# Quadratic attention product made in the second pass, stacked high and low parts, shared expert inside the routing tails

### What is the reference?

```
x = x + ln(attn(ln(x)))            # x: (2, 4096, 256)
x = x + ln(ffn(ln(x)))

attn: x = ln(x); qk = silu(x Wqk); v = silu(x Wv)            # v: 512 wide
      qq, lq, qkk, lk = rope(qk * gamma + beta)              # four heads of 64
      at   = relu(qq qkk^T / 64 + bias)^2                    # in groups of 64 rows
      quad = at v
      lin  = lq (sum over the sequence of lk^T v) / n
      out  = ln((silu(x Wg) * (quad + lin)) Wo)
ffn:  scores = softmax(x wg); best 4 groups of 8, best 4 of 32 experts
      each expert takes its first 1280 tokens, w1, w3, silu, w2, weighted
      y = sum over experts;  z = (silu(x sw1) * (x sw3)) sw2;  out = y + z
```

### Which lines change?

The first pass now keeps the values `vt` and the squared scores `at` of a whole batch on chip, and `weigh` and its copies to `qo_all` are gone. In the second pass `mix` accumulates the quadratic product into the bank of the linear product, instead of adding `qo_all` by an identity matmul or on VectorE. High and low parts of the linear keys are stacked in one operand (`pb`), those of the linear queries in `lq`, and the doubled sum in `kvd`, so that three matmuls become two. The copy `yo` of the output projection is gone: statistics and first normalisation read banks 4 and 5. Finally 28 of the 32 shared chunks move from the last loop into the tails of the second pass, four in each step of the first batch's tail and three in each of the second's; banks and loads are rearranged for this.

```diff
-        qo_all = sb("qo_all", [P, KH, S], F32, cA)
-        lqh, lql = sb("lqh", [P, S], F32R, cA), sb("lql", [P, S], F32R, cA)
+        vt = sb("vt", [P, NB * TB, H], F32, cA)
+        at = sb("at", [P, S], F32, cA)
+        lq = sb("lq", [P, S], F32R, cA)
...
+        TAIL = ((4, 4, 4, 4), (3, 3, 3, 3))
+        NTAIL = tuple(sum(t) for t in TAIL)
...
 # TensorE, first pass
                 def add_kv(g, t):
                     pe.wait_ge(d_vl, g * TB + (t + 1))
-                    three(bank[7][:, :], pbh[:, t, :], pbl[:, t, :], vh[:, t, :], vl[:, t, :], False, False, True) \
-                        .then_inc(p_kv, 1)
+                    nc.tensor.matmul(bank[7][:, :], pb[:, t, :], vh[:, t, :], start=False, stop=False, skip_group_check=True)
+                    nc.tensor.matmul(bank[7][0:QK, :], pb[:, t, 0:QK], vl[:, t, :], start=False, stop=False,
+                                     skip_group_check=True).then_inc(p_kv, 1)
...
                 def body(g, m, has_prev, ahead):
-                    if has_prev:
-                        pe.wait_ge(a_u, g + 1)
-                        weigh(g - 1)
                     pe.wait_ge(d_xl, g * KD + KD)
...
 # TensorE, second pass, mix
-                    adds = c in PE_ADDS
-                    ins = three(bank[2 + c % 2][:, :], kvh[:, c * P:(c + 1) * P], kvl[:, c * P:(c + 1) * P],
-                                lqh[:, cols(m)], lql[:, cols(m)], True, not adds)
-                    if adds:
-                        ins = nc.tensor.matmul(bank[2 + c % 2][:, :], ident, qo_all[:, c, cols(m)], start=False, stop=True)
+                    mix_ = bank[2 + c % 2]
+                    nc.tensor.matmul(mix_[:, :], kvd[:, c * P:(c + 1) * P], lq[:, cols(m)], start=True, stop=False,
+                                     skip_group_check=True)
+                    nc.tensor.matmul(mix_[:, :], kvl[:, c * P:(c + 1) * P], lq[:, cols(m)], start=False, stop=False,
+                                     skip_group_check=True)
+                    for t in range(TB):
+                        ins = nc.tensor.matmul(mix_[:, t * P:(t + 1) * P], vt[:, m * TB + t, c * P:(c + 1) * P],
+                                               at[:, m * BLK + t * P:m * BLK + (t + 1) * P], start=False, stop=(t == TB - 1),
+                                               skip_group_check=True)
                     ins.then_inc(p_lo, 1)
...
 # TensorE, second pass, wo_
                     pe.wait_ge(d_og, g * KH + KH)
                     if has_prev:
-                        pe.wait_ge(a_yo, g * 2)
+                        pe.wait_ge(a_n1, g)
...
 # TensorE, second pass, one step
+                    if m == NB:
+                        n = shared_of(b, m)[0]
+                        turn_e(n, 0, xs[n % GC], lambda: shared_in(n))
+                    for n in shared_of(b, m)[:2]:
+                        shared(n, b)
                     if on[0]:
                         for c in range(1, KH):
                             mix(g, c, m, on[1])
                         wo_(g, 0, on[1])
                         wo_(g, 1, on[1])
                     if on[3]:
                         turn_xf(g - 3, on[4])
+                    for n in shared_of(b, m)[2:3]:
+                        shared(n, b)
                     if on[4]:
-                        count(g - 4, on[0])
+                        count(g - 4, on[3])
+                    for n in shared_of(b, m)[3:]:
+                        shared(n, b)
...
+            def shared(n, b):
+                first, q = shared_of(b, NB)[0], n % 2
+                def arrived():
+                    shared_in(n + 1)
+                    pe.wait_ge(d_el, n + 1)
+                if n < last_shared(b):
+                    turn_e(n + 1, 0, xs[(n + 1) % GC], arrived)
+                if n == first:
+                    pe.wait_ge(d_wl, b + 1)
+                if n == first + 1:
+                    pe.wait_ge(a_n1, (b + 1) * NB)
+                up(n, q, 0, (1 + 3 * q, 2 + 3 * q), n < first + 2)
+                if n > first:
+                    down(n - 1, 1 - q, 0, 3, lambda: pe.wait_ge(a_eo, n - 1) if n > 1 else None)
...
 # ScalarE, second pass, one step (after roots; norm of rowb, yn, then:)
-                        norm(yb, yo, rs_b, nm_b, 0, a_n1)
+                        norm(yb, wo_out, rs_b, nm_b, 0, a_n1)
                     if on[3]:
                         turn(g - 3, on[4])
-                    if on[0]:
-                        if on[1]:
-                            act.wait_ge(a_n1, g)
-                        for h in range(2):
-                            act.wait_ge(p_wo, g * 2 + (h + 1))
-                            nc.scalar.activation(yo[:, 2 * h:2 * h + 2, :],
-                                                 bank[4 + h][:, :].rearrange("p (t d) -> p t d", t=2), ACT.Copy) \
-                                .then_inc(a_yo, 1)
+                    for n in shared_of(b, m)[2:]:
+                        shared(n, b)
...
 # VectorE, second pass, gated and one step
-                    if c not in PE_ADDS:
-                        nc.vector.tensor_tensor(mixed[:, :], both, qo_all[:, c, cols(m)], ALU.add).then_inc(d_mix, 1)
...
                     if on[1]:
-                        dve.wait_ge(a_yo, g * 2)
-                        stats(Own(dve, o_s1, g - 1), lambda t: yo[:, t, :], st_1, mv_b[:, 0:TB, :], TB, d_st1)
+                        dve.wait_ge(p_wo, g * 2)
+                        stats(Own(dve, o_s1, g - 1), wo_out, st_1, mv_b[:, 0:TB, :], TB, d_st1)
...
 # last loop
-            for n in range(NC):
+            for n in range(sum(NTAIL), NC):
```

More of the change, by code:

```diff
@@ L34, in build_program @@
     ROW = blank.shape[1]
[L35 removed]
+    TOP = 1 << 18
     HUGE = 3.0e38
@@ L178, in build_program @@
         hl = [sb(f"hl{i}", [P, KD, CH * P], F32R, c3) for i in range(2)]
+        xg = [sb(f"xg{i}", [P, CH, ROW], F32, c3) for i in range(NXB)]
         sx = [sb(f"sx{i}", [P, CH, 2], I32, c3) for i in range(NXB)]
@@ L211, in build_program @@
         g_w2 = sem("g_w2")
[L212 to L215, removed]
+        a_gs, a_root, a_n1, a_n2, a_n3, a_xft, a_exp = (sem(n) for n in (
+            "a_gs", "a_root", "a_n1", "a_n2", "a_n3", "a_xft", "a_exp"))
+        d_lql, d_og, d_st1, d_st2, d_st3, d_inv, d_x2, d_lg, d_hit, d_rec = (sem(n) for n in (
+            "d_lql", "d_og", "d_st1", "d_st2", "d_st3", "d_inv", "d_x2", "d_lg", "d_hit", "d_rec"))
         o_s1, o_s2, o_s3, o_inv, o_wb, o_rt, o_wt, o_fin = (sem(n) for n in (
@@ L268, in build_program, with shared_of, last_shared @@
         LAG = 4
-        PE_ADDS = (1, 3)
+        TAIL = ((4, 4, 4, 4), (3, 3, 3, 3))
+        NTAIL = tuple(sum(t) for t in TAIL)
+        def shared_of(b, m):
+            i = m - NB
+            first = sum(NTAIL[:b]) + sum(TAIL[b][:i])
+            return list(range(first, first + TAIL[b][i])) if i >= 0 else []
+        def last_shared(b):
+            return sum(NTAIL[:b + 1]) - 1
         def blocks_b(b, body):
@@ L353, in pass_a, with load_w, load_c, store_z @@
                 settled(sp)
+            def load_w(parts):
+                for j, w in enumerate(parts):
+                    sp.dma_start(wld[:, j], w.rearrange("(k p) n -> p k n", p=P)).then_inc(ld_w, 16)
+            def load_c(n):
+                sp.dma_start(xs[n % GC][:, :, :], xf_d[n * CH * P:(n + 1) * CH * P, :].rearrange("(p t) d -> p t d", t=CH)) \
+                  .then_inc(ld_c[n % GC], 16)
+            def store_z(n):
+                sp.wait_ge(a_eo, n + 1)
+                sp.dma_start(y_d[n * CH * P:(n + 1) * CH * P, :].rearrange("(p t) d -> p t d", t=CH), ez[n % GC][:, :, :]) \
+                  .then_inc(st_z[n % GC], 16)
             def pass_b(b):
@@ L370, in body @@
                             load_x(xb, g - 1, ld_xb)
+                    if m == NB - 1:
+                        sp.wait_ge(p_lo, (b + 1) * (NB * KH))
+                        load_w((sw1, sw3, sw2))
+                        for n in range(shared_of(b, NB)[0], shared_of(b, NB)[0] + GC):
+                            sp.wait_ge(st_xf[n // 2 % NRB], 16 * (n // 2 // NRB + 1))
+                            load_c(n)
+                    for n in shared_of(b, m):
+                        ahead = n + GC
+                        if ahead <= last_shared(b):
+                            sp.wait_ge(p_et, n + 1)
+                            sp.wait_ge(st_xf[ahead // 2 % NRB], 16 * (ahead // 2 // NRB + 1))
+                            load_c(ahead)
+                        if n > shared_of(b, NB)[0]:
+                            store_z(n - 1)
                 blocks_b(b, body)
+                store_z(last_shared(b))
                 sp.wait_ge(st_x2, (b + 1) * (16 * NB))
@@ L375, in pass_b @@
                     sp.wait_ge(st_xf[q], 16 * len(range(q, (b + 1) * NB, NRB)))
+                if b + 1 < NBATCH:
+                    for q in range(GC):
+                        sp.wait_ge(st_z[q], 16 * len(range(q, NTAIL[0], GC)))
                 settled(sp)
```

(168 more changed lines are left out.)

231 lines of the change are left out of this document (81 added, 150 removed).

### What did one profiled run look like?

One profiled execution on the slowest core, in us unless ns is written; L12 is line 12 of the kernel. 1 busy time (PEld: TensorE's weight loads), 2 busy tenths in 40 slices (PEclk: granted clock), 3 DMA queues, 4 the chain that ended last, 5 costly groups with the idle time before them and its releaser, 6 DMA issues. The chain is left out here.

```text
span 2049.7 us, 31606 instructions
## 1 busy us (share of the span) xinstructions
PE 1623.1 (79%) x11452; PEld 1500.0 (73%) x11452; DVE 1106.1 (54%) x3175; ACT 1021.8 (50%) x1872; POOL 1024.3 (50%) x741
## 2 busy tenths in 40 slices
PE   4777859983177989994259999999999999999900
PEld 3666747773156777773259999999999999999900
DVE  4635515677344753676524445555555555555556
ACT  2454415555144654664234455555555655555533
POOL 1523301377645531188740026666666666666644
PEclk9888979995578999996579999999999999999955
DMA  4587852455322122353233358778888788877764
GB/s 140 192 267 239 292 198 83 135 173 181 110 78 94 72 78 67 118 172 123 90 130 113 111 163 162 159 157 162 181 169 162 159 161 168 174 161 159 125 174 173
DMA packets 174121, 308.77 MB, mean 151 GB/s; under 512 B 20425, under 2 KB 121718, under 8 KB 172944
## 3 DMA queue, kind: packets, MB, share of 16 engines
q1 hardware_dynamic: 109056, 216.54, 33.2%
q0 software_dynamic: 62976, 88.23, 22.9%
q10 hardware_dynamic: 1936, 2.00, 0.3%
HBM read 183.60 MB, written 178.85 MB: 177 GB/s over the span
## 5 line engine op out<-in xcount | busy, mean ns | idle before, releaser
L572 POOL DMA_INDIRECT y_d<-eo,sx x320 | 503.0, 1572 | 394.8 <-ACT eo L795 218.3
L1275 PE MATMUL bank<-eh,wh 128*128 128x256 f32 x1536 | 446.1, 290 | 0.0
L1277 PE MATMUL bank<-eh,wl 128*128 128x256 f32 x1536 | 430.3, 280 | 0.0
L1276 PE MATMUL bank<-el,wh 128*128 128x256 f32 x1536 | 429.8, 280 | 0.0
L467 POOL DMA_INDIRECT xe_d<-row,dsti x256 | 268.9, 1050 | 88.2 <-issue 81.1
L1276 PEld LDWEIGHTS bank<-el,wh 128*128 128x128 f32 x1536 | 289.8, 189 | 0.0
L1275 PEld LDWEIGHTS bank<-eh,wh 128*128 128x128 f32 x1536 | 289.7, 189 | 0.0
L1277 PEld LDWEIGHTS bank<-eh,wl 128*128 128x128 f32 x1536 | 289.1, 188 | 0.0
L1201 DVE TENSOR_TENSOR hf<-bank,sa 128x512 f32<-128x512 f32 x192 | 132.6, 691 | 198.1 <-ACT sa L770 198.1
L770 ACT ACTIVATE sa<-bank 128x512 f32<-128x512 f32 x192 | 114.8, 598 | 230.3 <-PE bank L1277 230.3
L1276 PE MATMUL bank<-wl,hh 128*128 128x256 f32 x768 | 217.3, 283 | 0.0
(11 more groups left out here) (220 smaller groups left out, 3475.5 us busy)
## 6 DMA issues: line engine op xcount, KB each, us to landing
xe_d<-in_blank SPq DMA_DIRECT2D x32, 1445.0 KB, 15.9
xg<-xe_d SPq DMA_DIRECT2D x160, 289.0 KB, 3.2
wld<-in_w SPq DMA_DIRECT2D x96, 256.0 KB, 5.1
xa<-in_x SPq DMA_DIRECT2D x16, 512.0 KB, 3.8
xh_d<-xh SPq DMA_DIRECT2D x16, 512.0 KB, 3.5
xl_d<-xl SPq DMA_DIRECT2D x16, 512.0 KB, 3.0
xh<-xh_d POOLq DMA_DIRECT2D x16, 512.0 KB, 4.0
xl<-xl_d POOLq DMA_DIRECT2D x16, 512.0 KB, 4.8
```

Source lines behind the costliest of these rows:

```text
L572: pool.indirect_dma_start(y_d, bass.IndirectOffsetOnAxis(ap=sx[buf][:, t, 0:1], axis=0), eo[buf][:, t, :], None, bounds_check=NT + CAP - 1 ...
L1275: nc.tensor.matmul(dst_, ah, bh, start=start, stop=False, **kw)
L1276: nc.tensor.matmul(dst_, ah, bl, start=False, stop=False, **kw)
L1277: return nc.tensor.matmul(dst_, al, bh, start=False, stop=stop, **kw)
```

### How fast was the old version?

| | |
|---|---|
| median of three runs | 2046.82 us |
| profiled execution | 2051.52 us, span 2049.7 us |
| TensorE matmul busy | 1623.1 us (79%) |
| VectorE busy | 1106.1 us (54%) |
| ScalarE busy | 1021.8 us (50%) |
| GpSimd busy | 1024.3 us (50%) |
| mean granted clock of TensorE | 0.892 |

### What was predicted before the run?

Stages have different limits, so it added by stage: -131 +20 +30 -52 +150, near +17 us. With the wait put lower it came out slightly faster: 2030 us, range 1965 to 2100.

### Did it help?

The edit cost 6.7% of the run time.

The changed kernel takes 2186.95 us, the median of four runs (2185.32 to 2188.68), against 2047.19 us before: a ratio of 1.0675, 95% interval 1.0646 to 1.0704. It is 140 us slower. The profiled execution took 2185.32 us, with a span of 2183.5 us and a mean granted clock of 0.859.

The account below looks back on a forecast made before the run.

Parts of the forecast that it names:

- The step that failed first: Second passes: projection's wait for the normalisation, about 150 us in all, put lower since clock and overlaps may spare a third.
- The second step: First passes: quadratic product and one of three key-value matmuls leave; 32 us, 15 us and 5 us at the ends saved.
- The third step: Last loop: 28 of 32 shared chunks leave, about 131 us saved; about 20 us shown comes back, 30 in first tail.
- The first tail: First batch's routing tail: with 16 shared chunks it becomes about 30 us longer, at 25 to 29 us a step.
- The second pass with the quadratic product in it: Second pass: the quadratic product costs there roughly what dropping the identity add saved.
- the wait at its full price: Second passes: steps go from some 28 to 39 us, early blocks less; about 75 us a batch, 150 in all.
- the other side: Whole kernel: projection's wait costs its full price and TensorE's clock falls in the gaps, 2075 us; chance of slower 0.40.

### Why was the prediction wrong?

I forecast a slightly faster kernel, 2030 us within 1965 to 2100; it took 2186.95.

**The main cause: the output projection waits for the normalisation of the block before.** The change drops the copy of the projection's result, so the statistics and the first normalisation read the two banks that the next projection writes. TensorE then waits up to 12.8 us in each block but the first, 150.5 us in all, and the stretch from first to last projection grows from 165 and 158 us to 239 us in both batches, 155.5 us together. It is shown from both sides: with this one part made in the kernel before, the time went from 2048.5 to 2181.1 us; with the copy alone put back in the changed kernel, it fell from 2187.0 to 2067.1 us.

**The step that failed first: taking a third off a wait that was priced about right.** The prediction read the chain of statistics, root and three normalisations from the timeline, and priced the wait at 150 us for both batches. Then it took 34 us of that off, because "the clock and overlaps may spare a third of it", and so came out faster. Little was spared: the wait made in the kernel before lengthened the two stretches by 142 us, and the copy put back in the changed kernel shortened them by 132. No work was left to overlap it: TensorE takes its work in order, and the transposes and counts of the same step stand behind the projection. And the clock went the other way: over the second batch's stretch it was granted 0.99 before and 0.84 after, and the first projection tile after a wait takes 3.59 us instead of 1.89, TensorE having just been idle for 12.81 us. The page "TensorE: Matmul & The Clock Gate" of the Trainium skill (Part 1) says that the gate lets through half or all of the pulses, by how busy the array has recently been; by that rule a wait costs its own length and slow matmuls behind it, and the two tile times, nearly one to two, agree.

**The second step: taking matmuls out did not shorten the first passes.** The prediction saw TensorE busy 18.4 us of 20 there and took 52 us off the two first passes for the matmuls that leave. Measured: 5.6 us less in the first batch, 11.6 us more in the second. A busy share near one hid a chain from query projection to silu on ScalarE, heads on GpSimd, rotation on VectorE, transposes and scores, and so on to the next block's queries. In the kernel before, a turn of that chain in this pass, from one rotation to the next, took 20.6 to 20.7 us in the five at a granted clock of 1.00, and 27 us in the two at 0.87. From one of the five:

```profile
684.60 0.75 DVE L949 TENSOR_TENSOR hr<-hd,cos 128x512 f32<-128x512 f32 x1 [2.48 <-POOL hd L500]
...
688.08 0.68 DVE L955 TENSOR_TENSOR hr<-hr,prod 128x512 f32<-128x512 f32 x1
689.91 1.03 PE L1348 MATMUL bank<-cst,hr 128*128 128x128 f32 x8
```

The last two lines show how little TensorE lagged behind that chain: the rotated heads were done at 688.76, and TensorE turned to them at 689.91. By my estimate from these two rows, taking the quadratic product out could save 1.15 us of this turn, not 4. The same rotation in the changed kernel:

```profile
808.26 0.69 DVE L973 TENSOR_TENSOR hr<-hd,cos 128x512 f32<-128x512 f32 x1 [2.47 <-POOL hd L517]
```

VectorE waits as long for the heads (`hd`) in both, 2.48 and 2.47 us. The quadratic product had been done while the heads were made. Without it TensorE waits longer for the rotated heads: 11.4 us in this pass, where it waited 0.9 (the releaser is the rotation's last step, `hr`):

```profile
PE bank L1348 <- DVE hr L955: 0.9, 1, 0.9
```

```profile
PE bank L1373 <- DVE hr L979: 11.4, 7, 2.7
```

Its clock over the pass fell from 0.91 to 0.75, and the matmuls of the chain itself take longer: the transposes of the next rows took 1.97 us in the turn from 786.67, and 1.09 us in the turn from 684.60 before the change. With the old matmuls put back unread, the clock was 0.88 and the stretch 210.4 us again instead of 221.3. Single turns show the same. Here is one turn before the change, three turns in a row in the changed kernel, and one with the unread matmuls (length, then busy us of PE, PEld, DVE, ACT, POOL; PEclk, DMA, GB/s):

```profile
684.60:705.24 20.64, 18.95 (x122) 16.40 (x121) 14.46 (x30) 13.53 (x23) 11.80 (x7) 1.00 0.20 77
```

```profile
786.67:808.26 21.59, 18.74 (x96) 14.97 (x96) 14.24 (x29) 12.89 (x22) 11.59 (x7) 0.92 0.19 73
808.26:831.38 23.12, 18.84 (x86) 14.71 (x85) 14.25 (x30) 11.01 (x19) 11.60 (x7) 0.78 0.19 69
831.38:856.36 24.98, 21.30 (x83) 17.23 (x82) 14.22 (x29) 10.61 (x18) 11.59 (x7) 0.66 0.17 64
```

```profile
833.75:853.89 20.14, 18.05 (x118) 15.35 (x117) 14.22 (x30) 11.03 (x18) 11.58 (x7) 1.00 0.22 79
```

In these three the lower the clock, the longer the turn, from 21.59 us at 0.92 to 24.98 at 0.66; with the unread matmuls the last three turns took 20.1 us each at 1.00, the four before them 21.6 to 26.0 at 0.83 to 0.97. That the clock alone does this is the simplest reading, not a proof: nothing here changes the clock and nothing else. In the first batch the unread matmuls made the pass 3 to 4.5 us longer, so there the volume did count for something.

**The third step: moving the shared expert was worth less than its price in the last loop.** The prediction took 131 us for 28 chunks, less 30 us in the first tail and 20 us at the start of the experts, 81 net. With all chunks back in the last loop the changed kernel took 2216.7 us, so the move is worth 30. The first tail grew by 54 us instead of 30: in it TensorE waited 18.0 us for rows of the shared expert to load, and 14.9 and 11.8 us for VectorE and ScalarE, which it meets in a fixed order. And the stretch after the last projection gained 88 us by that pair of kernels, not 111.

**What held.** The second pass with the quadratic product in it costs little more than with the identity add: with the copy back, its stretches are 8 and 16 us longer than before the change. In each of them 12.0 us are waits before the routing counts, which the change moves to a bank that ScalarE still reads, where the kernel before waited 5.1 and 4.2 us for the same copy at a later place; the prediction had no term for this.

Put together, with the measured sizes in the prediction's places: -30 for the move (-81 predicted), +6 for the first passes (-52), +155 for the wait and the second passes (+150, then reduced), which makes 131 of the 140 us; the last part, some 9 us, is in the expert loop, below. So the discount on the wait is 34 of the 157 us by which the forecast missed, and the wait at its full price would still have given about 2064 us, near the 2075 that the prediction named as the other side. The first passes (58 us) and the move (51 us) are the larger errors.

### What carries over to other kernels?

A copy out of a result bank is not idle work when the copy is what lets the producer start again: before dropping it, draw the chain from the producer's last write to the last read of that bank, and add all of it to the step, for every step. Price such a wait from the timeline and leave it at that price, unless a named piece of independent work stands before it in the same engine's order. And a stage whose busiest engine stands at 90% can still be a chain: ask what each engine was waiting for, and what the work to be removed ran beside.

### What did the runs show of the hardware that I had not expected?

More work on TensorE made a stage shorter: 221 more matmul records in the first pass of the second batch, and 210.4 us instead of 221.3, at a granted clock of 0.88 instead of 0.75. In two other kernels with the same program of that pass it took 217.8 and 215.7 us, at 0.77 and 0.79.

In the last loop, at a granted clock of 1.00 and with TensorE busy throughout, the changed kernel issues 1686 matmuls and transposes in 200 us where the kernel before issued 1707. Two kernels that are the changed one with a single part undone (the copy put back, or all shared chunks back in the last loop) show 1686 and 1685; the kernel before with only the projection's wait added shows 1707. Here the windows of the changed kernel with the shared chunks back in the last loop, and then of the kernel before with the wait added:

```profile
1500.00:1700.00 200.00, 200.00 (x1685) 200.00 (x1684) 107.05 (x234) 115.49 (x235) 131.48 (x84) 1.00 0.81 168
```

```profile
1500.00:1700.00 200.00, 200.00 (x1707) 200.00 (x1706) 109.41 (x238) 117.14 (x239) 133.38 (x85) 1.00 0.80 162
```

So it comes with the change, 1.2% or about 9 us over the 160 expert chunks, and not with the move. The clock time says the same, so it is not a matter of records missing from a trace: from the first to the last transposes of the experts' rows the kernel before took 746.6 us, and the changed kernel with the shared chunks back in the last loop 756.1. The change also places the tiles of this loop differently on chip; whether that is the reason was not tried and stays open.
